# Forming the vector message times the direction per edge before the edge-sum product

### What does this kernel compute?

```python
o0a = sj * Y0
o0b = jnp.einsum('efi,ei->ef', vj, Yv) / np.sqrt(3.0)
s2 = jnp.stack([o0a, o0b], axis=-1).reshape(e, 2 * F)
ova = sj[:, :, None] * Yv[:, None, :]
ovb = vj * Y0
v2 = jnp.stack([ova, ovb], axis=2)
W = (h @ Wf2 + bf2) * rcut_ij[:, None]
m_s = s2 * W[:, :2 * F]
m_v = (v2.reshape(e, 2 * F, 3) * W[:, 2 * F:4 * F, None]).reshape(e, 6 * F)
...
agg = jax.ops.segment_sum(x_ij, idx_i, num_segments=n)
```

### Which lines change?

The scaled one-hots remain for the scalar message. For the vector message, ScalarE forms the x component times its direction, VectorE adds the y and z ones, and the sum over components is multiplied by the filter once and by the plain one-hot once, in place of three products with three scaled one-hots.

```diff
-        m1 = m.sb("m1", [P, GB, GC, 3, P])
+        m1 = m.sb("m1", [P, GB, GC, P])
+        along = m.sb("along", [P, 2, GC, P])
...
-                pe.wait_ge(hot_ok, g + 1)
+                pe.wait_ge(hot_ok, 2 * g + 1)
...
-                    for k in range(3):
-                        nc.tensor.matmul(B[:, 0:P], m1[:, u, c, k, :], hot[:, u, c, 1 + k, :],
-                                         start=first and k == 0, stop=False, skip_group_check=True)
+                    nc.tensor.matmul(B[:, 0:P], m1[:, u, c, :], one, start=first, stop=False, skip_group_check=True)
...
                 last.then_inc(hot_ok, 1)
+                act.wait_ge(got_in[u], 2 * count)
+                for c in range(GC):
+                    last = nc.scalar.mul(along[:, u % 2, c, :], got[:, u, c, P:2 * P], words[:, u, c, W_Y:W_Y + 1])
+                last.then_inc(hot_ok, 1)
...
-                act.wait_ge(hot_ok, g + 1)
+                act.wait_ge(hot_ok, 2 * g + 2)
...
-                W = [words[:, u, :, a * P:(a + 1) * P].unsqueeze(2).to_broadcast([P, GC, 3, P]) for a in (2, 3)]
+                W3 = words[:, u, :, 3 * P:4 * P].unsqueeze(2).to_broadcast([P, GC, 3, P])
+                dve.wait_ge(hot_ok, 2 * g + 2)
+                total = along[:, u % 2]
+                for k in (1, 2):
+                    for c in range(GC):
+                        last = nc.vector.scalar_tensor_tensor(out=total[:, c], in0=v[:, c, k], scalar=words[:, u, c, W_Y + k:W_Y + k + 1],
+                                                              in1=total[:, c], op0=ALU.mult, op1=ALU.add)
+                        last.then_inc(ready, 1)
+                    if k == 1:
+                        nc.vector.tensor_tensor(m3[:, u], v, W3, ALU.mult)
+                    dve.wait_ge(ready, 2 + 2 * GC * g + GC * k)
                 nc.vector.tensor_tensor(m02[:, u], s, words[:, u, :, 0:2 * P].rearrange("p c (a f) -> p c a f", a=2), ALU.mult)
-                nc.vector.tensor_tensor(m1[:, u], v, W[0], ALU.mult)
-                nc.vector.tensor_tensor(m3[:, u], v, W[1], ALU.mult).then_inc(msg_ok, 1)
+                nc.vector.tensor_tensor(m1[:, u], total, words[:, u, :, 2 * P:3 * P], ALU.mult).then_inc(msg_ok, 1)
```

### Where does the old version spend its time?

How to read it: one execution, slowest core, us unless ns; L and a number is a source line. 1 busy time by engine, 2 the same in 40 slices (tenths; PEclk the granted TensorE clock), 3 DMA queues, 4 the chain that set the end, 5 groups by cost and what they waited for, 6 DMA issues and landing times. The chain is left out here.

```text
span 5679.1 us, 104230 instructions
## 1 busy us (share of the span) xinstructions
PE 4833.8 (85%) x25234; PEld 3310.2 (58%) x25244; DVE 3851.8 (68%) x7190; ACT 2648.2 (47%) x6625; POOL 3342.3 (59%) x3663
## 2 busy tenths in 40 slices
PE   0799999989999999999999858877777777764998
PEld 0344455548888888888888735532222222264776
DVE  8977566647888888888888657755555555465554
ACT  0687877866666666666666523320000000021333
POOL 1577777767777777777677400007777777533433
PEclk7899999999999999999999979989999999856999
DMA  6556677767777787777777742217777777883776
GB/s 255 220 223 228 243 272 280 273 228 251 254 252 253 254 255 253 253 253 254 254 250 253 229 140 78 78 39 207 209 209 209 209 209 209 166 299 121 135 134 114
DMA packets 412007, 1207.12 MB, mean 213 GB/s; under 512 B 83292, under 2 KB 96816, under 8 KB 411184
## 3 DMA queue, kind: packets, MB, share of 16 engines
q0 software_dynamic: 227488, 725.83, 41.4%
q10 hardware_dynamic: 63360, 234.32, 12.7%
q1 hardware_dynamic: 121104, 246.36, 12.2%
HBM read 819.38 MB, written 386.87 MB: 212 GB/s over the span
## 5 line engine op out<-in xcount | busy, mean ns | idle before, releaser
L1490 POOL DMA_INDIRECT p_got<-table_b,p_index x880 | 835.9, 950 | 889.7 <-ACT p_index L1480 614.4
L833 POOL DMA_INDIRECT p_got<-table_a,p_words x880 | 913.5, 1038 | 565.5 <-DMA p_words<-rows 235.6
L1518 PE MATMUL p_ps_a<-p_got,p_hot 128*128 128x512 f32 x1760 | 840.2, 623 | 302.7 <-DMA p_got<-table_b,p_index 212.7
L371 POOL DMA_INDIRECT rows<-p_stage,p_index x784 | 813.4, 1038 | 392.4 <-issue 348.1
L861 PEld LDWEIGHTS p_ps_a<-p_hot,p_m 128*128 128x128 f32 x5280 | 728.5, 192 | 233.1 <-issue 0.9
L896 ACT ACTIVATE p_hot<-p_hot,p_words 128x128 f32<-128x128 f32 x2640 | 820.0, 389 | 14.4
L395 PE MATMUL p_ps_w<-p_wf,p_h 128*128 128x512 f32 x1568 | 818.7, 603 | 0.0
L946 DVE SCALAR_TENSOR_TENSOR p_sums<-p_sums,edge_keep,p_ps_a 128x1024 f32 x441 | 564.8, 1281 | 350.9 <-PE p_ps_a L864 350.8
L1518 PEld LDWEIGHTS p_ps_a<-p_got,p_hot 128*128 128x128 f32 x1760 | 328.5, 196 | 809.8 <-issue 745.0
L864 PE MATMUL p_ps_a<-p_hot,p_m 128*128 128x128 f32 x5280 | 734.1, 275 | 0.0
L861 PE MATMUL p_ps_a<-p_hot,p_m 128*128 128x128 f32 x5280 | 732.3, 275 | 0.0
(11 more groups left out here) (337 smaller groups left out, 7357.2 us busy)
## 6 DMA issues: line engine op xcount, KB each, us to landing
p_words<-rows ACTq DMA_DIRECT2D x440, 520.0 KB, 3.7
rows<-p_zeros SPq DMA_DIRECT2D x98, 520.0 KB, 2.7
p5b_rows<-moe SPq DMA_DIRECT2D x112, 256.0 KB, 3.4
agg<-p_sums SPq DMA_DIRECT2D x49, 512.0 KB, 4.4
p_agg<-agg SPq DMA_DIRECT2D x49, 512.0 KB, 4.3
p_got<-table_a,p_words POOLq DMA_INDIRECT x880
p_got<-table_b,p_index POOLq DMA_INDIRECT x880, 3.6
p_feat<-in_edges SPq DMA_DIRECT2D x98, 128.0 KB
```

The costliest lines, as they stand in the source:

```text
L371: nc.gpsimd.indirect_dma_start(out=io["rows"], out_offset=bass.IndirectOffsetOnAxis(ap=index[:, k, c:c + 1], axis=0), in_=stage[:, k, c, : ...
L833: nc.gpsimd.indirect_dma_start(out=got[:, u, c, :], out_offset=None, in_=io["table_a"], in_offset=bass.IndirectOffsetOnAxis(ap=words[:, u, ...
L1490: nc.gpsimd.indirect_dma_start(out=got[:, k, c, :], out_offset=None, in_=io["table_b"], in_offset=bass.IndirectOffsetOnAxis(ap=index[:, k, ...
L1518: nc.tensor.matmul(ps_a[:, g, :], hot[:, u % 2, c, :], got[:, u, c, :], start=(c % 2 == 0), stop=(c % 2 == 1)).then_inc(spent, 1)
```

### How fast was the old version?

| what | value |
|---|---|
| time, median of 3 (lowest to highest) | 5686.75 us (5683.23 to 5691.41) |
| profiled execution: time, span | 5680.91 us, 5679.1 us |
| busy: TensorE, VectorE, ScalarE, GpSimd | 4833.8, 3851.8, 2648.2, 3342.3 us |
| first and last start of the addition to the sums (L946, 441 times) | 1285.3 and 3232.5 us, 1947.2 us apart |
| in 1700 to 2100 us: TensorE, VectorE, ScalarE, GpSimd busy | 400.00, 328.93, 278.30, 288.54 us |
| in 1700 to 2100 us: granted TensorE clock, DMA | 1.00, 254 GB/s |

### What happened to the run time?

Run time went up by 5.0%.

The changed kernel takes 5970.16 us (5969.83 to 5972.57, 4 runs) against 5686.24 us of the kernel before in the same runs: a ratio of 1.0501, 95% interval 1.0488 to 1.0514. It is slower by 284 us, or 284 / 440 = 0.65 us a group.

The account below looks back on a forecast made before the run. TensorE paced the stage at 4.43 us a group; after the change ScalarE would, at 4.19 us, VectorE close behind at 4.0. About 4.17 us over 440 groups saves 114 us: 5,573 us, between 5,495 and 5,665 in eight cases of ten.

Parts of the forecast that it names:

- TensorE would need 0.89 us less a group: TensorE's direction products: two thirds of six records go, 0.45 us in each of two chunks, leaving about 3.54 us a group.
- VectorE would need 4.0 us a group: VectorE's work a group: 3.63 us, less 0.54 for the smaller message product, plus 0.80 and 0.1.
- the wait on VectorE's own results: VectorE's added wait in each group, entered in its sum as 0.1 us.
- The four added products: VectorE's four new 128-element products a group, estimated at 0.20 us each in a row, 0.80 us together.
- The 285 ns taken for one alone: VectorE: cost of one 128-element operation by itself, read from the profile before.
- ScalarE would pace the group at 4.19 us: ScalarE: 3.13 us of one-hots, 0.62 for two more scalings, 0.1 drain, 0.34 load issue; becomes the pacer.
- 4.17 us was carried on: Group time used for the total: from 4.43 to about 4.17 us, 0.26 us less in each of 440 groups.
- 0.44 us: ScalarE between two groups: 0.1 us drain of the last scaling and 0.34 us issue of the next load.
- the forecast gain: Whole stage: 0.26 us in each of 440 groups, 114 us, on the path that sets the end.
- The way to a slower kernel that the prediction named: Unhidden chain, gathered rows through ScalarE to VectorE and TensorE: 4.6 us a group, about 5,762 us; slower at all: 0.12.

### Why was the prediction wrong?

The forecast was 5,573 us, faster by about 114 us; the kernel took 5970.16 us, slower by 284 us. The main cause is a sequencer, the part of an engine that reads its instructions and hands them on. VectorE needs two values from memory in registers for each addition to the running sums, and its sequencer reads them. In the kernel before, the sequencer runs ahead and does this while the addition before is under way. The changed code makes VectorE wait for its own results between the added products and the last two message products. The sequencer stands at that wait, so the reads begin only behind it: 1.73 us from the product behind the wait to the addition, with 1.03 us of products over them. VectorE idles 0.63 to 0.83 us ahead of most additions and 356.7 / 441 = 0.81 us on average. With its own work, which grew from 3.63 to 4.26 us a group, that makes the 5.07 us of a group, against 4.43 us before. The idle time is as long as before the change (0.80 us), but then it was slack, in which VectorE waited for TensorE; now VectorE is the engine that sets the pace. With the reads moved ahead of the wait and nothing else changed, the kernel took 5735.15 us (1.0086 of the one before), which is 236 of the 284 us. With a single such wait put into the kernel before, and none of the change, it took 5881.45 us (1.0340).

Point by point:

- TensorE would need 0.89 us less a group and stop being the limit: right. A chunk is half a group, 128 edges; the products of the vector message with the direction take 0.22 us of TensorE's queue a chunk, in two records, against 0.67 us in six. TensorE now waits for the messages in nearly every group (433 of 440).
- VectorE would need 4.0 us a group. This is the step that failed, by a term that it left out: the register reads behind the wait, 0.81 us. Their records stood in the trace of the kernel before, under a running addition, and the sum counted the wait on VectorE's own results only as 0.1 us. That 0.1 us by itself was right: the pair of products ahead of the wait takes 0.64 us (2002.63 to 2003.27), the pair with no wait behind it 0.53 us (2001.23 to 2001.76). The four added products were undersized: 0.53 + 0.53 us between their starts and not 0.80. The 285 ns taken for one alone came from a row of another operation, which reads a product's result; the added ones take 346 ns. The engine's own work came to 4.26 us (2000.04 to 2004.30), where the forecast had 4.0 us, and with the idle time to 5.07 us, the measured group.
- ScalarE would pace the group at 4.19 us (4.17 us was carried on, without a reason given): wrong for the changed kernel, where ScalarE waited 386.5 us in all for VectorE's last message product. It is right in kind once the reads are out of the way, and then too small in size. The kernel with the reads ahead takes 4.51 us a group. ScalarE's operations take 3.71 us (1999.88 to 2003.59 us in the timeline of the kernel with the reads ahead) where the forecast had 3.75, but between two groups it idles 0.61 to 0.63 us, and 1.11 us at each turn of its loop, where the forecast had 0.44 us. With the reads ahead and ScalarE's two products left out, the kernel falls to 5639.63 us; with two of VectorE's four left out instead, it stays at 5730.33 us.
- So even without the failed step the forecast gain would not have come: with the reads out of the way the kernel is still 48 us slower than before (5735 us against 5687), by ScalarE.
- The gain itself had a lower ceiling than TensorE's queue suggests. With one product in place of three, the sum over components left out and nothing added elsewhere, the kernel took 5521.41 us, 166 us less than before; row loads and gathers, at 275 GB/s from 1700 to 2100 us against 254 before, are then among the longest waits. That they are the limit is inferred. The forecast did not reach this limit, so it did not spoil it.
- The way to a slower kernel that the prediction named, each group waiting in turn on the chain from gather through ScalarE to VectorE, did not happen: VectorE waited 9.4 us in all for ScalarE in the changed kernel.

The added products also bear on a rule. The Trainium skill, page VectorE: DVE Perf Modes, section The TRN2 errata, says that operations from SBUF pay a fixed extra cost each, which weighs most on small operands. The traces agree that a small operation is dear for its size: VectorE's message products take 420 ns for 256 elements, 692 for 512 and 950 for 768, so the first 256 cost 420 ns and each further 256 only 258 to 272 ns, and an added product takes 346 ns for 128.

What stays open is why the register reads, whose records sum to about 1.1 us, take 1.6 us of the sequencer. The kernel with the reads ahead and ScalarE's products left out takes 4.31 us a group on average, where most of its groups take 4.20. About half of the difference is VectorE's wait for gathered rows ahead of its first added product, 24.0 us in all; the other half stays open too.

### What carries over to other kernels?

Before adding a wait to an engine's stream, look at what its sequencer does behind that point: register reads that were free because they ran ahead became serial with the engine here, and moving them in front of the wait took that time back. Whether other work of a sequencer, such as a branch, does the same was not tried. An engine that idles for another by 0.80 us a group has that slack only as long as its sequencer runs ahead: with the wait put into the kernel before, its slack was used up and a group grew by 0.43 us. For an engine that is to take on work, count what it spends between two groups, loop turn included, from the starts of its first operation in consecutive groups, and not by adding up durations.

### What did the runs show of the hardware?

- In most groups a read of one value into a register takes 0.3 us of VectorE's sequencer, with 0.19 us of register work behind it. Near a store of finished sums it can take longer: 308 ns in the group at 2000 us, 634 ns in the one whose addition started at 1598.84 us, which the profile puts down to that store:

```profile
L952 DVEq TENSOR_LOAD <-edge_out_i x1: 634/634/634, 1596.9 to 1596.9; - x1
```

```profile
1598.84 1.28 DVE L958 SCALAR_TENSOR_TENSOR p_sums<-p_sums,edge_keep,p_ps_a 128x1024 f32 x1 [1.03 <-DMA agg<-p_sums]
```

  The longest such read in the changed kernel took 1528 ns. The 51 additions with 0.97 to 1.99 us of idle time ahead of them are about as many as the 49 stores; no run took the store away, so that the store stretches the read is inferred from their coming together.
- Idle time of VectorE marked "issue" ahead of the additions was, in the changed kernel, its own sequencer at work on registers: it fell from 293.6 us to nothing with the reads moved ahead. In the kernel before with one wait added, a gap of the same 1.04 us named TensorE once, though TensorE's products had been over for 1.01 us.
